# A convolution and a gated feed-forward block on eight cores: the first four tiles of P are grown chunk by chunk, and w3's first four tiles take turns

### What does this kernel compute?

```python
def attn(x, filt):                     # x (4, 4096, 1024), filt (2048,)
    # correlation along the tokens: out[t] = sum_i filt[i] * x[t + i], by FFT, for every channel
    conv = irfft(rfft(xt, n=pad) * rfft(filt[::-1], n=pad))[..., L-1:L-1+seq]
def ffn(x):
    h = silu(tlin(x, w1, s1)) * tlin(x, w2, s2)      # 1024 -> 4096
    h = gelu(tlin(h, h1, sh1))                       # 4096 -> 4096
    h = gelu(tlin(h, h2, sh2))                       # 4096 -> 4096
    return tlin(h, w3, s3)                           # 4096 -> 1024
x = layernorm(x + attn(x, filt))
x = layernorm(x + ffn(x))
```

### What was edited?

- Four tiles of P (those of M = 0 and 1) are no longer made of O, A and B. Their four PSUM pairs grow straight from the even and odd chunks E0, O0, E1, O1, ... E5, O5: tile i takes tap f from chunk i + f, nine taps of six matmuls, 216 in all, where M = 0 and 1 took 28 taps of six, 168. A0, A1, B0, B1 go, and six E chunks are split besides.
- M = 2, 3 run all P taps, then all B taps, then A.
- VectorE makes the filters T0 and T1 and the sums of neighbouring filter blocks, which GpSimd made or which went with the first filters; GpSimd's accumulating loads start without waiting for them. The filters arrive in three pieces instead of two; the identity is loaded by ScalarE's queue.
- The order of splits, evictions and layer norms on VectorE and ScalarE is new (the take of a tile and its norm are apart).
- In w3, the first four tiles of a pass share each of the first eight pieces as it lands.

```diff
 tensor_program
-        t.wait_ge(s_fp, 1)
-        grown(0)
+        for c in range(2 * ND):
+            k, j = "EO"[c % 2], c // 2
+            t.wait_ge(s_lo, split_no[k, j])
+            h, l = xh[k][j], xl[k][j]
...
+            for i in range(4):
+                f = c - i
+                if 0 <= f < NTAP:
+                    for g in range(2):
+                        o = slice(g * 512, (g + 1) * 512)
+                        t.matmul(pp[i][:, o], Fh[:, 0, f, :], h[:, o], start=f == 0, stop=False)
+                        t.matmul(pp[i][:, o], Fh[:, 0, f, :], l[:, o], start=False, stop=False)
+                        mm = t.matmul(pp[i][:, o], Fl[:, 0, f, :], h[:, o], start=False, stop=f == NTAP - 1)
+            mm.then_inc(s_pc, 1)
+        t.wait_ge(s_fg, 1)
         for M in (2, 3):
             for k in range(5):
                 zp(M, k)
+        for M in (2, 3):
             for k in range(4):
                 zb(M, k)
-            za(M)
+        za(2)
+        za(3)
...
-            for dh in range(2):
-                for tl in range(NTP):
-                    order = [i for i in range(NOG) if i % NB < NB - 1] + [NB - 1, NOG - 1]
-                    for i, ic in enumerate(order):
...
+            early = [i for i in range(NOG) if i % NB < NB - 1]
+            for tl in range(4):
+                w3_room(tl, 0)
+            for c in range(8):
+                t.wait_ge(s_w3[c], 16 * (p + 1))
+                for tl in range(4):
+                    for ic in early:
+                        if ic // 4 == c:
+                            w3_mm(tl, 0, ic, ic == 0, False)
+            t.wait_ge(s_gelu, 4 * n + 4)
+            for tl in range(4):
+                w3_mm(tl, 0, NB - 1, False, False)
+                w3_mm(tl, 0, NOG - 1, False, True)
+            for dh in range(2):
+                for tl in range(4 if dh == 0 else 0, NTP):
+                    w3_room(tl, dh)
+                    for ic in range(NOG):
...
+                        w3_mm(tl, dh, ic, ic == 0, ic == NOG - 1)
 vector_program
-        fprep(0, 0, 2)
-        v.wait_ge(s_xld[1], 16)
+        fprep(0)
+        lo("E", 0)
         lo("O", 0)
-        diffs(0)
-        v.drain()
-        lo("A", 0)
-        fprep(1, 2, NTAP)
-        for j in range(1, 7):
+        fprep(1)
+        lo("E", 1)
+        fprep(2)
+        lo("O", 1)
+        prep(2)
+        prep(3)
+        fsums(0, Fp, s_fg)
+        for j in range(4, NJP):
             prep(j)
-        p_odd(0)
-        prep(7)
-        p_odd(1)
+        fprep_q(0)
         prep(8)
-        prep(9)
+        fprep_q(1)
+        for j in (9, 10, 11):
+            prep(j, False)
         p_odd(2)
...
 gpsimd_program
-        g.wait_ge(s_fp, 2)
-        g.wait_ge(s_lo, split_no["A", 5])
-        fprep(0)
-        for i in range(16, 20):
-            accumulate(i)
-        g.drain()
-        fprep(1)
-        for i in range(20, 2 * NJ):
+        for i in range(2 * NJP, 2 * NJ):
             accumulate(i)
```

More of the change, by code:

```diff
@@ L60 @@
 NTAP = 9
+ND = 6
+FPIECES = ((0, 2), (2, 5), (5, NTAP))
 NFB = 13
@@ L87, in build_nc @@
     s_const = sem("s_const")
-    s_fld = [sem(f"s_fld{i}") for i in range(2)]
+    s_scl = sem("s_scl")
+    s_fld = [sem(f"s_fld{i}") for i in range(3)]
     s_xld = [sem(f"s_xld{i}") for i in range(NSTG)]
@@ L101, in build_nc @@
     s_fp = sem("s_fp")
+    s_fg = sem("s_fg")
+    s_fq = sem("s_fq")
     s_sub = sem("s_sub")
@@ L154, in build_nc @@
     Fl = cb("Fl", [128, 3, NFB, 128], BF16)
-    Pb = [cb(f"Pb{i}", [128, D], F32) for i in range(8)]
+    Pb = [cb(f"Pb{i}", [128, D], F32) for i in range(4)]
+    es_e = contextlib.ExitStack()
+    xE = [es_e.enter_context(nc.sbuf_tensor(f"xE{i}", [128, 2, D], BF16)) for i in range(ND)]
+    es_e.close()
+    xh["E"], xl["E"] = [e[:, 0, :] for e in xE], [e[:, 1, :] for e in xE]
+    Pb += [cb(f"Pb{i}", [128, D], F32) for i in range(4, 8)]
     snap = [cb(f"snap{i}", [128, D], F32) for i in range(2)]
@@ L186, in build_nc @@
     y = [Rf[:, a, q, :] for a, q in YCELL]
-    split = [(k, j - (k == "B")) for j in range(NJ) for k in "OBA" if k != "B" or j not in (0, NJP)]
+    split = []
+    for j in range(NJ):
+        split += [("E", j)] * (j < ND) + [("O", j)]
+        if 3 <= j < NJP or j > NJP:
+            split.append(("B", j - 1))
+        if j >= 2 and j not in (9, 10, 11):
+            split.append(("A", j))
+        if j == 11:
+            split += [("A", 9), ("A", 10), ("A", 11)]
     split_no = {kj: n + 1 for n, kj in enumerate(split)}
+    subs = [kj for j in range(2, NJ) for kj in (("B", j - 1), ("A", j)) if kj in split_no]
+    sub_no = {kj: n + 1 for n, kj in enumerate(subs)}
     def last_user(j):
         return min(j, 3) if j < NJP else 4 + min(j - NJP, 7)
-    subs = [kj for kj in split if kj[0] != "O"]
-    sub_no = {kj: n + 1 for n, kj in enumerate(subs)}
     def bank(n):
@@ L232, in room @@
         def room(M, kind):
[L234 to L238, removed]
+            if kind == "P":
+                t.wait_ge(s_pev if M < 6 else s_yev, (0, 0, 1, 3, 5, 6)[M] if M < 6 else M - 5)
+            elif M < 4:
+                t.wait_ge(s_pev, 2 * M - 2)
+            else:
+                t.wait_ge(s_podd if M < 6 else s_yodd, M - 3 if M < 6 else M - 5)
         def zp(M, k):
@@ L256, in za @@
                 tap(M, "A", k, s_za)
[L258 to L270, removed]
-            za(M)
-            za(M + 1)
-        t.wait_ge(s_fp, 1)
-        grown(0)
+        for c in range(2 * ND):
+            k, j = "EO"[c % 2], c // 2
+            t.wait_ge(s_lo, split_no[k, j])
+            h, l = xh[k][j], xl[k][j]
+            for n, (a, _) in enumerate(FPIECES):
+                if a == c:
+                    t.wait_ge(s_fp, n + 1)
+            for i in range(4):
[8 more added lines that the diff above has]
+        t.wait_ge(s_fg, 1)
         for M in (2, 3):
@@ L278, in tensor_program @@
                 zp(M, k)
+        for M in (2, 3):
             for k in range(4):
                 zb(M, k)
-            za(M)
+        za(2)
+        za(3)
         t.wait_ge(s_fq, 1)
-        grown(4)
+        for k in range(6):
+            if k < 5:
+                zp(4, k)
+            if 1 <= k:
+                zp(5, k - 1)
+            if 1 <= k < 5:
+                zb(4, k - 1)
+            if 2 <= k:
+                zb(5, k - 2)
+        za(4)
+        za(5)
         for M in (6, 8, 10):
@@ new lines, in w3_room, with w3_mm @@
+            def w3_room(tl, dh):
+                if dh == 1:
+                    t.wait_ge(s_y, p * 16 + tl + 1)
+                elif tl == 0:
+                    t.wait_ge(s_comb, 5 * n)
+                elif tl <= 2:
+                    t.wait_ge(s_copy, 2 * n + tl)
+                else:
+                    t.wait_ge(s_comb, 5 * n + tl - 2)
+            def w3_mm(tl, dh, ic, first, last):
+                va = (V11 if tl < 4 else V12, XT[p] if tl < 4 else V22)
+                a, q = W3CELL[dh * 8 + ic // 4]
+                mm = t.matmul(bank(tl), R[:, va[ic // NB], ic % NB, (tl % 4) * 128:(tl % 4 + 1) * 128],
+                              R[:, a, 4 * q + ic % 4, :], start=first, stop=last)
+                if last:
+                    mm.then_inc(s_pw3, 1)
@@ L391, in vector_program, with fprep @@
+            for dh in range(2):
+                for tl in range(4 if dh == 0 else 0, NTP):
+                    w3_room(tl, dh)
+                    for ic in range(NOG):
+                        if dh == 1 and tl == 0 and ic % 4 == 0:
+                            t.wait_ge(s_w3[8 + ic // 4], 16 * (p + 1))
+                        w3_mm(tl, dh, ic, ic == 0, ic == NOG - 1)
     def vector_program(v):
-        def fprep(n, a, b):
+        def fprep(n):
+            a, b = FPIECES[n]
             v.wait_ge(s_fld[n], 16)
@@ L399, in fprep, with fsums, fprep_q @@
                 v.drain()
-            g = slice(NTAP + a // 2, NTAP + b // 2)
             v.tensor_sub(Fp[:, a:b, :], Fst[:, a:b, 0, :], Fst[:, a:b, 1, :])
             v.drain()
-            v.tensor_add(Fp[:, g, :], Fp[:, a:b // 2 * 2:2, :], Fp[:, a + 1:b // 2 * 2:2, :])
             v.tensor_copy(Fh[:, 0, a:b, :], Fp[:, a:b, :])
             v.drain()
-            v.tensor_copy(Fh[:, 0, g, :], Fp[:, g, :])
-            v.tensor_sub(Fl[:, 0, a:b, :], Fp[:, a:b, :], Fh[:, 0, a:b, :])
+            v.tensor_sub(Fl[:, 0, a:b, :], Fp[:, a:b, :], Fh[:, 0, a:b, :]).then_inc(s_fp, 1)
+        def fsums(f, src, fin):
             v.drain()
-            v.tensor_sub(Fl[:, 0, g, :], Fp[:, g, :], Fh[:, 0, g, :]).then_inc(s_fp, 1)
+            v.tensor_add(Fq[:], src[:, 0:8:2, :], src[:, 1:9:2, :])
+            v.drain()
+            v.tensor_copy(Fh[:, f, NTAP:NFB, :], Fq[:])
+            v.drain()
+            v.tensor_sub(Fl[:, f, NTAP:NFB, :], Fq[:], Fh[:, f, NTAP:NFB, :]).then_inc(fin, 1)
+        def fprep_q(n):
+            src = Fst[:, :, n, :]
+            v.tensor_copy(Fh[:, 1 + n, 0:NTAP, :], src)
+            v.drain()
```

(185 more changed lines are left out.)

32 lines of the change are left out of this document (11 added, 21 removed).

### Where does the old version spend its time?

How to read it: one execution, slowest core, us unless ns; L and a number is a source line. 1 busy time by engine, 2 the same in 40 slices (tenths; PEclk the granted TensorE clock), 3 DMA queues, 4 the chain that set the end, 5 groups by cost and what they waited for, 6 DMA issues and landing times.

```text
span 2531.5 us, 30110 instructions; the slowest of 8 cores (2514.4 to 2531.5 us)
## 1 busy us (share of the span) xinstructions
PE 2474.4 (98%) x11248; PEld 1108.7 (44%) x11248; DVE 1195.5 (47%) x1874; ACT 433.3 (17%) x601; POOL 229.0 (9%) x394
## 2 busy tenths in 40 slices
PE   6999999999999999999989999999999999999988
PEld 2434444444444444444434444444444444444433
DVE  7577332345444574444415333354444754544414
ACT  3333211111111111111100111121111111111100
POOL 1310000000000000000110000000000000000200
PEclk8879999999999999999989999999999999999989
DMA  5785544455555555555594444455555555554671
GB/s 179 169 219 156 128 79 75 75 83 85 90 86 89 87 86 90 85 91 84 91 199 109 84 75 75 75 85 91 87 89 85 90 85 91 84 92 84 107 168 67
DMA packets 86542, 255.98 MB, mean 101 GB/s; under 512 B 24416, under 2 KB 24416, under 8 KB 86400
## 3 DMA queue, kind: packets, MB, share of 16 engines
q0 software_dynamic: 54496, 198.34, 46.5%
q1 hardware_dynamic: 31904, 55.71, 6.8%
HBM read 413.40 MB, written 20.97 MB: 172 GB/s over the span
## 4 chain that ended last, share of the span: by engine, by line
PE 91%; DMA 3%; DVE 2%; DVEq 2%; issue 1%; POOL 0%; POOLq 0%; ACT 0%; ACTq 0%; SPq 0%
PE pp L357 59%; PE pp L316 17%; PE pp L386 8%; DMA R<-w 2%; PE pp L226 2%; PE pp L227 2%; PE pp L228 2%; DVEq L439 1%; DMA stg<-x 1%; DVEq L427 0%; DVE xlB L433 0%; DVEq L424 0%; DMA eye_sb<-eye 0%; DVE ws L544 0%; DVE ws L543 0%
## 5 line engine op out<-in xcount | busy, mean ns | idle before, releaser
L357 PE MATMUL pp<-R,ws 128*128 128x512 bf16 x5120 | 1149.6, 380 | 6.7 <-DVE ws L544 6.7
L357 PEld LDWEIGHTS pp<-R,ws 128*128 128x128 bf16 x5120 | 501.4, 98 | 613.5 <-issue 11.7
L357 PE MATMUL pp<-R,wq 128*128 128x512 bf16 x2048 | 483.8, 379 | 0.0
L541 DVE TENSOR_TENSOR ws<-wq 128x512 bf16<-128x512 bf16 x256 | 108.4, 424 | 718.5 <-DMA wq<-h 394.1
L316 PE MATMUL pp<-Rx,wq 128*128 128x512 bf16 x2048 | 442.4, 379 | 0.0
L357 PEld LDWEIGHTS pp<-R,wq 128*128 128x128 bf16 x2048 | 200.4, 98 | 241.6
L316 PEld LDWEIGHTS pp<-Rx,wq 128*128 128x128 bf16 x2048 | 200.4, 98 | 241.6
L835 POOL DMA_DIRECT2D wq<-h x256 | 135.1, 528 | 1427.1 <-PE pp L357 1365.8
L386 PE MATMUL pp<-R 128*128 128x512 bf16 x1024 | 231.2, 388 | 16.3 <-DMA R<-w 16.3
L590 DVE SCALAR_TENSOR_TENSOR R<-pp,scl_sb,tb 128x1024 bf16<-128x1024 f32 x64 | 82.2, 1284 | 296.9 <-PE pp L316 290.4
L748 ACT ACTIVATE tb<-pp 128x512 f32<-128x512 f32 x64 | 38.3, 598 | 1057.5 <-PE pp L357 1057.5
(11 more groups left out here) (84 smaller groups left out, 1268.1 us busy)
## 6 DMA issues: line engine op xcount, KB each, us to landing
wq<-h POOLq DMA_DIRECT2D x256, 512.0 KB, 5.7
wq<-w POOLq DMA_DIRECT2D x64, 512.0 KB, 5.3
stg<-x SPq DMA_DIRECT2D x40, 512.0 KB, 6.6
R<-w POOLq DMA_DIRECT2D x32, 512.0 KB, 28.4
stg<-x POOLq DMA_DIRECT2D x24, 512.0 KB, 8.9
x1f<-x1f SPq DMA_DIRECT2D x16, 512.0 KB, 3.0
Rf<-x1f SPq DMA_DIRECT2D x16, 512.0 KB, 24.5
out<-Rf SPq DMA_DIRECT2D x16, 512.0 KB, 2.6
```

Of the source, the lines that this page charges most:

```text
L357: mm = t.matmul(bank(7 * rr + j), w[:, b * 128:(b + 1) * 128], R[:, a, 4 * q + b, :], start=q == 0 and b == 0, stop=q == 3 and b == 3)
L541: v.tensor_add(e[:, 0:512], quad(0, 1), quad(3, 4))
```

### How fast was the old version?

| | us |
|---|---|
| time, median of 3 (lowest to highest) | 2526.6 (2525.97 to 2526.78) |
| the profiled execution: time | 2533.07 |
| its span on the slowest core (core 0) | 2531.5 |
| its spans on all cores | 2514.4 to 2531.5 |
| mean granted clock of core 0, of core 2 (the shortest span) | 0.978, 0.991 |
| TensorE busy, core 0 | 2474.4 (98%) |
| VectorE busy, core 0 | 1195.5 (47%) |
| idle of TensorE in front of the convolution's matmuls (L226) | 25.4 |
| idle of TensorE in front of w3's matmuls (L386) | 16.3 |

### What happened to the run time?

New time over old: 0.9872, so faster.

The changed kernel takes 2495.22 us (median), the kernel before 2526.69 us in the same comparison: the ratio is 0.9872, with a 95% interval from 0.9852 to 0.9891, so 1.3% less, 31.5 us by the medians. The forecast was 2498 us, in a range of 2484 to 2512.

What follows compares the result with a forecast made beforehand. TensorE was taken to bound the kernel. The convolution's 3 us and w3's 25 us sum to 28 us saved, giving 2498 us, range 2484 to 2512.

Steps and rivals of the forecast that it cites:

- w3 term: w3's two passes: matmuls missing while pieces land, 12.7 us a pass, nearly all of 25 us together coming back.
- the clock falls between the bursts: w3's passes: besides 16.3 us of waits for pieces, the clock drops; both losses counted within the 25 us.
- The convolution's term: Stretch up to 277.6 us: fewer waits and less half speed against 48 more matmuls, put at 3 us gained.
- the 48 cost 10 to 12.5 us: Convolution: 216 matmuls for four tiles of P instead of 168, the extra ones costing TensorE 10 to 12.5 us.
- the waits behind the first matmul: Convolution: TensorE's 13.5 us of waits for split chunks after its first matmul fall to about 6 us.
- The feared case: Convolution: TensorE held at 0.81 to its end, plus waits at accumulated chunks; 30 us more, near 2533 us; slower 0.07.

### Why was the prediction right, and where it was wrong?

The time was right: forecast 2498 us, measured 2495.22, against 2526.69 before. The main cause is that w3's first tile no longer waits alone for w3's pieces as they land, but shares them with three more: with this loop alone, cores that keep their clock ended 22.3 us sooner (2497.6 against 2519.9 us). The second cause lies in the convolution, whose part alone gave 8.4 us: GpSimd's accumulating loads no longer stand behind its making of the filters T0 and T1, and with that alone put back the whole change lost 13.9 us. That the sum came so near is partly luck: of its two terms one was 3 us too high and the other 5 us too low.

The w3 term was right in its mechanism: TensorE had been short of work while the pieces landed. The forecast of 25 us against 22.3 is a term that was mis-sized: it counted the missing matmuls of core 0 alone, 12.7 us in each pass, and the mean core had 11 to give. Two tiles in turns gave 16.4 us, four gave all that there was: 110.5 us for a pass is 512 matmuls at 0.216 us each.

"And the clock falls between the bursts" is true of the rows, and counting the missing matmuls was the sound way to put both losses into one sum. But the clock is a small part: with useless matmuls in the gaps TensorE kept its full clock, and only 1.9 to 4.5 us came back (mean spans of two executions). While TensorE waits for a landing anyway, slow matmuls hide in the wait; only those behind the last landing cost something. The Trainium skill, "TensorE: Matmul & The Clock Gate", section "HAM oscillation — how this bites in real kernels", describes this pattern: the work on one loaded slice is shorter than the wait for the next, and the clock falls in that wait. The trace of before agrees with it (bursts of three and four matmuls, waits of 1.1 to 2.1 us, a clock that falls to 0.50); of the gain here, the clock is 1.9 to 4.5 us of 22.3.

The convolution's term was the one that failed: 3 us forecast, 8.4 measured. Two steps of it were wrong.

- The four early tiles of P take 216 matmuls where 168 stood before, and "the 48 cost 10 to 12.5 us". They cost nothing that shows. With 72 of the 216 left out the mean span was 2489.2 us against 2488.9. The prediction charged these matmuls to the end of the convolution, though TensorE has to wait for other engines behind them in any case. In the kernel after, the chain of waits from 126 to 188 us is nearly all VectorE and landings; with fewer matmuls TensorE waited 8.6 us for the eviction of a P tile and ended the convolution no sooner.
- The gain was looked for in the waits behind the first matmul, of which 13.5 us were to fall to 6. The early ones did go, on a core whose clock was not held from 15.3 us to nothing before 112 us. But they were not what set the end: with the filters back on GpSimd they stayed away too (some 2 us were left before 90 us), and the convolution ended at 272 to 276 us, later than the 268 to 271 of before. What set it came later, the landing of the accumulated chunks. GpSimd issued the fifth of these loads at 93.9 us before, at 71.0 us with the change and at 91.1 us with the filters put back. In front of it stood, before, 16 us in which GpSimd did nothing that the profile shows and 9 us for the second filter. These rows stood in the chain of waits of before, and the prediction did not use them. Putting the filters back cost more than the convolution's whole gain (13.9 against 8.4 us), so the rest of the new order, with the filters where they were, is a loss of some 5 us; the two ranges for the end of the convolution agree with that.

The prediction also rested on a core whose clock was held. The two profiles alone, 2531.5 and 2493.4 us, differ by 38 us, of which 14.4 lie in the convolution; on core 3 the same two profiles give 6.5 there. The feared case, a hold at 0.81 from the start to the end of the convolution, was not seen with the change in any trace. A hold from about 120 us to the end does occur, and then costs 17 us and not 30: executions of the change with a held pair took 2508 to 2509 us, those of the kernel before mostly 2547 to 2553.

### What carries over to other kernels?

Where an accumulation meets its operand piece by piece as it lands, let as many outputs share each piece as make its work last as long as the next landing takes; below that the gain goes with the work per piece (one tile 123.8 us, two 115.2, four 110.5 for the same pass). Before charging added work to an engine, ask which engine's chain ends the stage: 15 us of TensorE's matmuls were free where VectorE and the loads set the pace. And look at what stands in front of a load in the program of the engine that issues it: two small filters there, with the pause ahead of the second, cost 13.9 us.

### What did the runs show of the hardware that was not expected?

A third clock beside full (2.4 GHz) and half (1.2 GHz) appears in the rows: 0.81 of full, granted to a pair of neighbouring cores, in some executions and not in others. It lasted 150 to 210 us where it began in the convolution, and twice it came in the last 100 us (from 2440 us on for some 60 us, cores 6 and 7 of the run with w3's turns alone; from 2490 us on for some 30 us, cores 2 and 3 of the kernel before). At it 192 matmuls fit in 50 us (0.26 us each). In one case it began at about 30 us, in others past 100, and it ended while TensorE was busy (50.00 of 50 us, from 250 to 300 us). Of eight cores two, four or six were held at a time, and the held pairs changed from execution to execution. The Trainium skill, "TensorE: Matmul & The Clock Gate", section "Seeing it yourself", tells of a current limit that takes a whole die to 13/16 (81.2%) and holds it while the load lasts. The ratio agrees with these rows. The extent differs in most executions: here it was pairs of cores, and most of the 2500 us of dense matmuls ran at 1.00 (mean clock 0.994 and 0.995 of all eight cores of the kernel after). It agrees in one execution of the convolution's part alone, in which the four cores of one die had a mean clock of 0.811 to 0.814 and spans of 2992 to 3008 us. What starts and ends it stays open.
